# One stream of interleaved attention heads, with queries kept in SBUF, in a transformer layer with routed experts

## The edit

- Heads of a chunk with many pairs and of one with few now alternate: 3,0,0 eight times, then 3,1 eight times, then 2,1 eight times, then the last eight heads of chunk 2. Tails follow in the order of chunks 0, 3, 1, 2.
- The queries of a chunk are held whole in SBUF and loaded once, without the zero half; a score matmul contracts over the head's own 64 partitions, where it contracted over 128 with half of the query rows zero. The normalised result overwrites the queries of its head.
- When a head ends, VectorE copies its 65 rows of sums from PSUM to SBUF. The reciprocal and the multiply read that copy, and the multiply reads the spread reciprocals straight from PSUM. The copy to `bc_sb`, on ScalarE or VectorE, is gone, and `rcs` has two buffers.
- The reciprocal, the second layernorm, and the router's work on VectorE are placed where four pairs in a row have no mask. A tail's steps are two or four pairs apart; they were four to ten.
- 186 casts are queued before the first expert's weights, and the rest go three to a block in stage 4 instead of two.

```diff
-CAST3 = 198
+CAST3 = 186
...
-            qz = EC(nc.sbuf_tensor("qz", [128, DT, 2, 512], BF16))
+            qa = [EC(nc.sbuf_tensor(f"qa{i}", [128, DT, 512], BF16)) for i in range(2)]
+            qa = [qa[0], qa[1], qa[0], kT_sb[:, :, SQ:SQ + 512]]
...
+            ao_sb = [EC(nc.sbuf_tensor(f"ao_sb{i}", [128, 512], F32)) for i in range(3)]
+            rcs = [EC(nc.sbuf_tensor(f"rcs{i}", [128, 512], BF16)) for i in range(2)]
...
+            ORD = [0, 3, 1, 2]
+            HEADS = []
+            for r in range(8):
+                HEADS += [(3, r), (0, 2 * r), (0, 2 * r + 1)]
+            for r in range(8):
+                HEADS += [(3, 8 + r), (1, r)]
+            for r in range(8):
+                HEADS += [(2, r), (1, 8 + r)]
+            HEADS += [(2, 8 + r) for r in range(8)]
...
+            def window(g):
+                while g + 4 <= NG and not all(free[g:g + 4]):
+                    g += 1
+                for i in range(g, min(g + 4, NG)):
+                    free[i] = False
+                return g
+
+
+            INV_AT = {window(G0[x + 1] + 4): x for x in range(NX - 1)}
+            EV_AT = {G0[x + 1] + 2: x for x in range(NX - 1)}
+            BC_AT = {g + 4: x for g, x in INV_AT.items()}
+            MUL = {x: g for g, x in BC_AT.items()}
+
+            STEP_AT, CHOOSE_AT, WEIGH_AT, RANK_AT, PLACE_AT = {}, {}, {}, {}, {}
+            g = 0
+            for k in range(3):
+                g = max(g, MUL[XL[ORD[k]]] + 2)
+                for s in range(NSTEP - 1):
+                    if s in P_AT and P_AT[s] % 2 == 1:
+                        g = window(g)
+                        STEP_AT[g] = (k, s)
+                        g += 4
+                    else:
+                        STEP_AT[g] = (k, s)
+                        g += 2
...
             def pool3(e):
...
                 cast_pieces(e, CAST1, CAST3)
 
-                e.wait_ge(s_mm, HB[NJ - 1] + 14 * NPR[NJ - 1])
-                e.wait_ge(t_mm, NSTEP * (NJ - 2) + 14)
+                e.wait_ge(s_mm, G0[NX - 2])
+                e.wait_ge(t_mm, NSTEP + 14)
...
                     for kk in range(2):
-                        k = 2048 * kk + kp * 128
-                        ins = e.matmul(sps[g % 2][:, kk * 512 + c0:(kk + 1) * 512], kT_sb[:, ft, k:k + 128],
-                                       qz[:, ft, h % 2, c0:512], start=True, stop=True)
+                        c = 2048 * kk + kp * 128
+                        ins = e.matmul(sps[g % 2][:, kk * 512 + c0:(kk + 1) * 512], kT_sb[po:po + 64, ft, c:c + 128],
+                                       qa[j][po:po + 64, ft, c0:512], start=True, stop=True)
...
-                    if kp == 0 and hg >= 2:
-                        e.wait_ge(ao_done, hg - 1)
+                    if kp == 0 and x >= 2:
+                        e.wait_ge(av_ev, x - 1)
...
+                def take_av(x):
+                    e.wait_ge(av_mm, G0[x + 1])
+                    if x >= 3:
+                        e.wait_ge(ao_done, x - 2)
+                    e.tensor_copy(ao_sb[x % 3][0:65, :], aops[x % 2][0:65, :]).then_inc(av_ev, 1)
+
+                def invert(x):
+                    e.wait_ge(av_ev, x + 1)
+                    if x >= 2:
+                        e.wait_ge(bc_mm, x - 1)
                     with nc.allow_low_precision(reason="softmax denominator reciprocal cast to bf16 for the selector broadcast matmul"):
-                        e.reciprocal(rcs[0:1, :], aops[hg % 2][64:65, :]).then_inc(rc_done, 1)
+                        e.reciprocal(rcs[x % 2][0:1, :], ao_sb[x % 3][64:65, :]).then_inc(rc_done, 1)
...
+                    e.wait_ge(bc_mm, x + 1)
+                    e.tensor_mul(qa[j][po:po + 64, h // 2, :], ao_sb[x % 3][0:64, :], bcps[0:64, :]).then_inc(ao_done, 1)
...
-                        if s in (2, 7) and n_cast < NP:
+                        if s in (2, 5, 8) and n_cast < NP:
```

More of the change, by code:

```diff
@@ L436, in build_program @@
             rkps = tP[:, 320:352].rearrange("p (a q) -> p a q", a=4)
-            ca_in, wo_in, qz0, mcum0 = sem("ca_in"), sem("wo_in"), sem("qz0"), sem("mcum0")
-            q_in = [sem(f"q_in{f}") for f in range(DT)]
+            ca_in, wo_in, mcum0 = sem("ca_in"), sem("wo_in"), sem("mcum0")
+            q_in = [[sem(f"q_in{j}_{f}") for f in range(DT)] if j in (0, 3) else [sem(f"q_in{j}")] * DT for j in range(NJ)]
             s_mm, p_exp, p_msk, av_mm = sem("s_mm"), sem("p_exp"), sem("p_msk"), sem("av_mm")
-            rcs0, rc_done, bc_mm, ao_done = sem("rcs0"), sem("rc_done"), sem("bc_mm"), sem("ao_done")
+            rcs0, av_ev, rc_done, bc_mm, ao_done = sem("rcs0"), sem("av_ev"), sem("rc_done"), sem("bc_mm"), sem("ao_done")
             xr_in = [sem("xr_in0"), sem("xr_in1")]
@@ new lines, in build_program @@
+            HEADS += [(2, 8 + r) for r in range(8)]
+            NX = len(HEADS)
+            G0 = [sum(NPR[j] for j, h in HEADS[:x]) for x in range(NX + 1)]
+            NG = G0[NX]
+            WHERE = [(x, j, h, kp) for x, (j, h) in enumerate(HEADS) for kp in range(NPR[j])]
+            XL = [max(x for x in range(NX) if HEADS[x][0] == j) for j in range(NJ)]
+            MSK = [kp >= 4 * j for x, j, h, kp in WHERE]
+            NMSK = [sum(MSK[:g + 1]) for g in range(NG)]
+            free = [not m for m in MSK]
@@ new lines, in build_program @@
+            g = 0
[9 more added lines that the diff above has]
+                        g += 2
+                g = window(g)
+                CHOOSE_AT[g] = k
+                WEIGH_AT[g + 3] = k
+                RANK_AT[g + 4] = k
+                g = window(g + 6)
+                PLACE_AT[g] = k
+                g += 4
@@ L455, in first_col @@
+            assert g < NG
             def first_col(j, kp):
                 return 128 * max(0, kp - 4 * j)
[L458 to L470, removed]
-            def sync3(e):
[L473 to L497, removed]
-                e.wait_ge(wf_out, 64)
@@ L500, in load_q @@
[L500 to L515, removed]
-            def pool3(e):
[L518 to L522, removed]
+            def turned(q):
+                k, i = q // 4, q % 4
+                return NSTEP * k + ((10, 13, 16, 19)[i] if k == 3 else (6, 11, 16, 19)[i])
@@ new lines, in tile_of @@
+            def tile_of(q):
+                return 4 * ORD[q // 4] + q % 4
+            def sync3(e):
+                for ft in range(DT):
+                    e.dma_start(qa[3][:, ft, :], qT_s[ft, :, 1536:2048]).then_inc(q_in[3][ft], 16)
+                    e.dma_start(qa[0][:, ft, :], qT_s[ft, :, 0:512]).then_inc(q_in[0][ft], 16)
+                    if ft == 0:
+                        e.dma_start(masks_sb[:], masks_d[:, :, :]).then_inc(ca_in, 16)
+                        e.dma_start(sel_sb[:], sel0_d[:, :]).then_inc(ca_in, 16)
+                e.dma_start(xr[0][0:1, :], bo_d[:, :]).then_inc(bo_in, 16)
+                e.dma_start(trils_sb[:], trils_d[:, :]).then_inc(ca_in, 16)
+                e.dma_start(qa[1][:, :, :], qT_s[:, :, 512:1024].rearrange("f p q -> p f q")).then_inc(q_in[1][0], 16)
+                load_x(e, 1)
+                e.wait_ge(bo_rdy, 2)
+                load_x(e, 0)
+                for k in range(NJ):
+                    for i in range(4):
+                        store_tile(e, 4 * k + i)
+                    if k == 0:
+                        e.wait_ge(t_mm, 14)
+                        e.dma_start(qa[2][:, :, :], qT_s[:, :, 1024:1536].rearrange("f p q -> p f q")).then_inc(q_in[2][0], 16)
+                    e.wait_ge(w_rdy, k + 1)
+                    e.dma_start(h_s[ORD[k] * 512:(ORD[k] + 1) * 512, 512:520].rearrange("(a p) q -> p a q", p=128),
+                                wf[:, :, :]).then_inc(wf_out, 16)
+                for i in range(2):
+                    e.wait_ge(x2_out[i], 128)
+                    e.wait_ge(h_out[i], 128)
+                e.wait_ge(wf_out, 64)
@@ new lines, in load_x, with store_tile @@
+            def load_x(e, q):
+                if q >= 2:
+                    e.wait_ge(x2_out[q % 2], 16 * (q // 2))
+                t = tile_of(q)
+                e.dma_start(xr[q % 2][:, :], xk_d[t * 128:(t + 1) * 128, :]).then_inc(xr_in[q % 2], 16)
+            def store_tile(e, q):
+                t = tile_of(q)
+                e.wait_ge(ln2_rdy, q + 1)
+                e.dma_start(h_s[t * 128:(t + 1) * 128, 0:512], hx[q % 2][:, :].bitcast(F32)).then_inc(h_out[q % 2], 16)
+                e.dma_start(x2_s[t * 128:(t + 1) * 128, :], xr[q % 2][:, :]).then_inc(x2_out[q % 2], 16)
+                if q + 2 < OT:
+                    load_x(e, q + 2)
@@ L523, in pool3 @@
+            def pool3(e):
+                e.memset(rcs[0][:, :], 0.0)
+                e.memset(rcs[1][:, :], 0.0).then_inc(rcs0, 1)
                 e.wait_ge(rcs0, 1)
@@ L541, in scores @@
                 def scores(g):
[L542 to L545, removed]
+                    x, j, h, kp = WHERE[g]
+                    ft, c0, po = h // 2, first_col(j, kp), 64 * (h % 2)
```

(153 more changed lines are left out.)

50 lines of the change are left out of this document (12 added, 38 removed).

## What the kernel has to compute

```python
def layer(x):                                    # cut to what matters
    q, k, v = split_heads(layernorm(x) @ w_qkv.T + b_qkv)
    q, k = rope(q), rope(k)
    s = where(causal, q @ k.T / sqrt(64), -inf)
    x = x + merge_heads(softmax(s) @ v) @ w_out.T + b_out
    h = layernorm(x)
    w, idx = top_k(softmax(h @ router_w), 2)
    w = w / w.sum()
    return x + sum_over_chosen(w * (silu(h @ gate[idx]) * (h @ up[idx])) @ down[idx])
```

## Baseline

| what | value |
|---|---|
| time, median of 3 | 2741.53 us (2724.16 to 2942.01) |
| profiled execution, its own time | 2746.78 us |
| its span on the slowest core (core 5) | 2744.9 us |
| spans of the 8 cores | 2667.0 to 2744.9 us, granted clock 0.923 to 0.927 |
| PE busy in the span | 2216.4 us (81%) |
| DVE busy | 1262.0 us (46%) |
| ACT busy | 859.8 us (31%) |
| q0 (software DMA: casts, weights, gathers) | 287.18 MB, 58.8% of 16 engines |

### Profiler output for the unedited kernel

One profiled execution on the slowest core, in us unless ns is written; L12 is line 12 of the kernel. 1 busy time (PEld: TensorE's weight loads), 2 busy tenths in 40 slices (PEclk: granted clock), 3 DMA queues, 4 the chain that ended last, 5 costly groups with the idle time before them and its releaser, 6 DMA issues. The chain is left out here.

```text
span 2744.9 us, 40401 instructions; the slowest of 8 cores (2667.0 to 2744.9 us)
## 1 busy us (share of the span) xinstructions
PE 2216.4 (81%) x11303; PEld 1011.6 (37%) x11303; DVE 1262.0 (46%) x2858; ACT 859.8 (31%) x1312; POOL 631.1 (23%) x749
## 2 busy tenths in 40 slices
PE   0688799456788899997049899798999999999991
PEld 0233344123333333332024344343444444444440
DVE  1455576376665555544154334243343434343446
ACT  0122122145686798894001111111111111111110
POOL 0000000110010010000014344343433334333425
PEclk9899999778999999998569999999999999999995
DMA  9999997799999999959713835729344172544028
GB/s 171 153 143 144 147 147 100 105 117 125 147 114 138 140 112 135 133 62 155 148 32 55 264 75 137 209 48 261 85 132 156 41 245 82 207 126 162 18 100 284
DMA packets 138979, 367.52 MB, mean 134 GB/s; under 512 B 62929, under 2 KB 71377, under 8 KB 126994
## 3 DMA queue, kind: packets, MB, share of 16 engines
q0 software_dynamic: 101584, 287.18, 58.8%
q1 hardware_dynamic: 32578, 73.57, 9.5%
q10 hardware_dynamic: 4608, 4.20, 0.6%
HBM read 1012.68 MB, written 156.57 MB: 426 GB/s over the span
## 5 line engine op out<-in xcount | busy, mean ns | idle before, releaser
L682 ACT ACTIVATE p_sb<-sps 128x1024 bf16<-128x1024 f32 (+3 forms) x640 | 543.8, 894 | 226.8 <-PE sps L550 208.5
L1189 DVE SCALAR_TENSOR_TENSOR gp_sb<-th_sb,guP 128x256 bf16<-128x256 bf16 x429 | 180.6, 421 | 703.3 <-ACT th_sb L1082 703.3
L1082 ACT ACTIVATE th_sb<-guP 128x256 bf16<-128x256 f32 x429 | 164.8, 384 | 1059.6 <-PE guP L1032 1059.6
L1032 PE MATMUL guP<-kT_sb,hgT 128*128 128x512 bf16 x1872 | 449.1, 383 | 16.7 <-DMA kT_sb<-wtabs,wrow_i 14.7
L565 PE MATMUL aops<-p_sb,v_sb 128*128 128x512 bf16 (+3 forms) x1280 | 357.4, 363 | 85.5 <-DVE p_sb L711 56.7
L1032 PE MATMUL guP<-v_sb,hgT 128*128 128x512 bf16 x1560 | 374.1, 383 | 52.9 <-DMA v_sb<-wtabs,wrow_i 41.0
L550 PE MATMUL sps<-qz,kT_sb 128*128 128x512 bf16 (+3 forms) x1280 | 360.0, 365 | 61.5 <-DMA perm_sb<-trils 32.0
L140 POOL DMA_DIRECT2D wtabs<-wtab x231 | 121.9, 528 | 1040.2 <-DMA wtabs<-wtab 1039.5
L985 POOL DMA_INDIRECT kT_sb<-wtabs,wrow_i x228 | 226.1, 992 | 404.9 <-PE yP L1051 378.1
L1032 PEld LDWEIGHTS guP<-kT_sb,hgT 128*128 128x128 bf16 x1872 | 183.7, 99 | 244.4 <-issue 29.6
L985 POOL DMA_INDIRECT v_sb<-wtabs,wrow_i x190 | 188.4, 992 | 362.7 <-PE yP L1051 342.4
(11 more groups left out here) (162 smaller groups left out, 1721.2 us busy)
## 6 DMA issues: line engine op xcount, KB each, us to landing
wtabs<-wtab POOLq DMA_DIRECT2D x231, 512.0 KB
xbuf<-xk SPq DMA_DIRECT2D x32, 512.0 KB, 14.0
ys<-y_sb SPq DMA_DIRECT2D x39, 256.0 KB
kT_sb<-wtab POOLq DMA_DIRECT2D x6, 1536.0 KB, 32.0
xr<-xk SPq DMA_DIRECT2D x16, 512.0 KB, 7.9
x2s<-xr SPq DMA_DIRECT2D x16, 512.0 KB, 13.7
kT_sb<-x2s SPq DMA_DIRECT2D x16, 512.0 KB, 7.8
out<-kT_sb SPq DMA_DIRECT2D x16, 512.0 KB, 6.1
```

The source lines that it names most:

```text
L682: e.activation(p_sb[:, g % 4, :, c0:512], sps[g % 2][:, :].rearrange("p (a q) -> p a q", a=2)[:, :, c0:512], AF.Exp, scale=0.125).then_inc ...
L1032: ins = e.matmul(guP[n % 2][:, :], hgT[b % 2][:, dt, :], w_sl[s][:, dt * 512:(dt + 1) * 512], start=(dt == 0), stop=(dt == DT - 1))
L1082: e.activation(th_sb[:, :], guP[n % 2][:, 0:256], AF.Tanh, scale=0.5).then_inc(th_done, 1)
L1189: e.scalar_tensor_tensor(gp_sb[:, :], th_sb[:, :], 1.0, guP[n % 2][:, 0:256], ALU.add, ALU.mult).then_inc(gp_done, 1)
```

## Expected

Attention was taken as bounded by TensorE, floor near 540 us, with VectorE balanced; 640 instead of 750 us expected. Sum: -110 + 35 + 5 + 5, about -65 us, giving 2675 us, 2595 to 2780 us for 8 in 10.

## On the chip

Change in run time: +3.3%.

| what | before | after |
|---|---|---|
| time, median of 4 | 2742.41 us | 2847.64 us (2811.45 to 3043.27) |
| ratio of undisturbed executions, 95% interval | | 1.0327 [1.0171, 1.0483] |
| profiled execution, its own time | 2746.78 us | 2840.17 us |
| its span on the slowest core (core 5 in both) | 2744.9 us | 2838.6 us |
| granted clock, 8 cores | 0.923 to 0.927 | 0.901 to 0.917 |

The kernel became slower, by about 90 us; the interval of the ratio runs from 47 to 132 us. 54 us are in the stream of heads on core 5 (from the first score matmul to the last normalisation) and 19 us in its later start. In some executions of any of these kernels one die shows a lower clock and the time is some per cent longer: the ratios leave those out, the medians of the table don't.

What follows compares the result with a forecast made beforehand.

Steps and rivals of the forecast that it cites:

- 110 us won by interleaving: Attention: alternating heads with many and few keys was to cut it from 750 to 640 us.
- 35 us lost to changes of the matmul's shape: Attention: 1280 changes between 64-partition score and 128-partition value matmuls, at about 0.03 us each, were to add 35 us.
- a later start: Start of attention: twice the query bytes move before the first matmul, adding 5 us.
- casts moved into the expert stage: Expert stage: twelve casts moved there were to cost perhaps 5 us.
- 0.03 us for a change of shape: Attention on TensorE: the assumed price of each change between 64 and 128 partitions, two a pair, priced by no row.
- group of heads 3,0,0: Attention: three heads needing 17 us of TensorE and 18 of VectorE, expected to take 21 us with waits.
- The rival that came true: Attention: each shape change exposes a weight load, 0.15 us or more, 190 us, total about 2830; slower by over 2%: 0.17.
- The floor: Attention on TensorE: 544 x 0.87 = 473 us for pairs, some 70 for spreads and woven tails, near 540 us.
- groups with woven tails: Later part of attention: groups of heads with tails were to take about 22 and 21 us, the last ones 13.5.
- The reload of x from DRAM: Attention: denser tails were to meet this reload behind the casts, some 20 us more.
- The last tail of the kernel: After attention: 115 us that hang on x behind the weight loads, expected to stay.

## Looking back

### Why the prediction was wrong

**What was predicted.** 2675 us, that is 65 us faster: 110 us won by interleaving heads with many and few keys, 35 us lost to changes of the matmul's shape, 10 us elsewhere (5 for a later start, 5 for casts moved into the expert stage). Measured: a ratio of 1.0327 [1.0171, 1.0483], about 90 us slower.

**The main cause of the slowdown.** Score matmuls over 64 partitions between value matmuls over 128. With that part alone put into the kernel before, attention took 865 us (mean of the cores) instead of 748, and the kernel 2837.32 and 2872.88 us beside 2749.39 to 2756.69. With that part alone taken out of the changed kernel, its stream of heads (first score matmul to last normalisation) fell from 802 to 836 us to 713 to 717 us, and the kernel took 2714.00 and 2745.99 us. The means of the cores give 117 us one way and 101 us the other.

**The step that failed first: 0.03 us for a change of shape.** The prediction said that no row priced it and took 0.03 us. Rows of the changed kernel show matmuls of the other shape 0.53 to 0.54 us after the first two, where two of 512 columns had taken 0.43: a change costs 0.107 us, so that a whole pair (two score and two value matmuls) takes 1.07 us and not 0.86. That is close to one weight load (95 to 99 ns). In the kernel before, the weights of the value matmuls began to load 0.21 us ahead of their matmul, and in the changed one each load behind a change begins with its matmul, so the time passes before the load. With only every other score matmul over 64 partitions, which keeps the number of changes, a pair still took 1.07 us; so it is the change that costs, not the narrow matmul. The Trainium skill, TensorEngine Tiling (Array Packing), section Key Properties, says: "Changing tiling mode (not just tile) drains the TensorE". The trace agrees that changing has a price, 0.107 us. Whether that time is a drain, a weight load that can't run ahead, or both, the runs don't tell apart.

**A part that nobody priced: the clock.** 1280 gaps of 0.107 us are 137 us, but at full clock half of that or more vanishes in waits that were there: the last chunk of the kernel before grew by 27 us and not 55, and a group of heads 3,0,0 of the stream by 1.0 us and not 5. The rest comes with the granted clock. In the kernel before with the narrow score matmuls, the first 126 us of attention ran at 0.50 of full clock, 1.2 GHz, where they had run at 0.77; in the changed kernel the first 200 us had 0.83, and 0.98 with all 128 partitions. Each time TensorE was shown busier at the lower clock (102.9 us instead of 81.1 us of 126; 193.5 instead of 172.2 us of 200). Summing (1 - granted clock) x length over the stretches of the stream on core 5 gives 34 + 4 + 24 + 7 + 10 = 79 us for the changed kernel and 4 + 6 + 6 + 8 = 24 us with 128 partitions. By this estimate up to 55 of the 86 us between the two streams on that core are clock.

The cores give a second estimate. The same stream ran on 16 cores, eight of the changed kernel and eight of the one with its casts put back, and took 800 us at a mean granted clock of 0.90 and 877 us at 0.81; within 3 us, all sixteen lie on 737 us plus 0.81 us for each us of (1 - granted clock) x length. Carried on to the clock that the kernel with 128 partitions had (0.97), which no core with narrow scores had, this gives 753 us. Of the 101 us on the mean of the cores, some 38 would then be the gaps themselves and some 64 the clock; on core 5 the clock's share would be 45 of 86. That fits with a whole pair, which takes 1.07 us at full clock and 1.93 at 0.50.

That the shapes bring the lower clock is shown by the single change in either direction; by what mechanism is open.

**The rival that came true.** The prediction named it: each change empties the array and exposes a weight load, then 0.15 us or more and 2830 us. It was right that each change costs TensorE far more than 0.03 us. Its total came near by luck: the gap was 0.107 us, a good part of the gaps hid in waits, and the clock, which the rival didn't have, made up the rest. The rival was given too small a chance. The row that could have raised it was in the trace before: the value matmuls' weights were loaded 0.21 us ahead of use, so a loss of that lead had some 0.1 us of weight load to expose.

**The second step that failed: 110 us from interleaving.** The idea held in direction. With the shapes taken out (all score matmuls over 128 partitions) the stream took 715 us instead of 748 on the mean, and TensorE's waits for masks, 56.7 us before, were down to about 1 us. But it gave 33 us, not 110. The floor was computed from 0.87 us of TensorE for a whole pair, and ScalarE was left out. It needs more: four whole exps in a row took 3.85 us and six took 5.92 us, 0.96 to 0.99 us each. A group of heads 3,0,0 was forecast with 17 us of TensorE and 18 of VectorE, 21 us in all. It took 23.2 us at full clock, of which ScalarE was busy 19.6 us (137.2 us over seven groups on core 5), and TensorE waited 1.9 us for exps and 1.5 us for reciprocals. In the later part, groups with woven tails averaged 25.9 and 22.8 us where 22 and 21 were forecast, and the last heads 15.9 and not 13.5. Part of it is the density of the tails: a second layernorm holds VectorE for some 7 us, and TensorE waits for the rows that VectorE has yet to copy (33 us in all). With the steps of the first tail four pairs apart instead of two, and of the second three, the stream took 700 us; on core 5 about half of that gain was idle time of TensorE (106 us, then 97) and half a slightly higher clock. How the 110 us divide beyond that isn't known: interleaving was not run without the other parts of the change. The reload of x from DRAM, for which the prediction set 20 us, shows up in no wait of these streams.

**What held.** The first score matmul came 13 us later on the mean of the cores (5 us were forecast), 19 us on core 5: the queries are whole, so twice the bytes come first, and the queue paused within them; the wait for the last of the small loads behind them was 46.7 us on core 5 and had been 32.0. The last tail of the kernel stayed as it was, 117 us and 115. The 12 casts moved into the expert stage could not be priced: with them put back the ratio was 1.0249 [1.0125, 1.0374], inside the interval of the whole change. The expert stage was 33 us shorter on the mean of the cores then (1308 us for 1341), but three kernels with that stage as it was before took 1311 to 1347 us for it, and the stream happened to be 21 us longer.

**The sum as measured, core 5.** 19 us for the later start, 54 us for the stream (32 won by the interleaving and what came with it, 86 lost to the shapes), 2 us for the last tail, and 19 us for the expert stage, which varies by as much between runs: with the expert stage untouched and only the shapes changed, the mean of the cores rose by 18 us as well.

### What to carry to other kernels

Before narrowing a matmul to the partitions that it needs, count how often the instruction stream would change shape. Here a zero-padded contraction over 128 partitions was cheaper than one over 64, since the narrow one streamed its columns no faster (two matmuls of 512 columns are recorded with 0.60 us in either shape) and cost 0.107 us at each change, and part of the clock. When a stream is balanced, take its floor from each engine in turn, from the spacing of back-to-back instructions in the timeline; here ScalarE's 0.96 to 0.99 us for a pair lay above TensorE's 0.87.

### What the runs showed of the hardware that was not expected

- A change between matmuls over 64 and over 128 partitions cost 0.107 us at full clock, whichever way it went (0.53 to 0.54 us for 0.43), with no such cost between two matmuls of one shape: with one narrow matmul in four the pair took 1.07 us, as with two.
- A high busy share of TensorE in the profile did not mean a high clock. In the kernel before with narrow scores, core 0 was shown busy for 49.08 of 50 us (990 to 1040 us) at a granted clock of 0.50, right after 46.45 of 50 us at 0.64, and went to 1.00 in the next 50 us with 48.33 us busy.
- With 128 partitions in all matmuls the cores agreed within 4 us on the length of attention (748 to 751, 713 to 717, 698 to 701 us). With narrow scores they differed by 34 us in the changed kernel (802 to 836 us) and by 28 us in the kernel before (856 to 884 us), though by only 6 us (831 to 837 us) with every other score matmul narrow. With the casts put back, the stream of the changed kernel differed by 77 us (800 to 877). The length of the low-clock stretches differed from core to core; what sets it is open.
